# A graph-network kernel on one core: VectorE's bias addition to half of the dense rows, in four operations of 256 columns instead of one of 1024

### What does this kernel compute?

```python
h = relu(layernorm(x))
m = relu(concat(h[src], edge_attr) @ msg_w1 + msg_b1) @ msg_w2 + msg_b2
agg = segment_sum(m, dst, num_segments=100000)
u = relu(concat(h, agg) @ upd_w1 + upd_b1)
out = x + u @ upd_w2 + upd_b2
```

### Which lines change?

The one operation of 1024 columns becomes four operations of 256 (two tiles each). They stand between other operations: piece 0 after chunk 1 of the normalisations (tiles 4 to 7), piece 1 after chunk 2 (tile 8), piece 2 after output addition 2, piece 3 after the edge rows' addition. Each waits for the chunk whose tiles it changes. `v_c2` now counts four a group, and addition 0 waits for the first two pieces of its group, addition 1 for all four. For the first group the four pieces stand in one row before the loop. GpSimd's, TensorE's, ScalarE's and SyncE's lists are as before.

```diff
-            def with_c2(g, r):
-
-                dve.wait_ge(s_y, (Q - 1) * g + QV)
+            def with_c2(g, r, piece):
+
+                dve.wait_ge(s_y, (Q - 1) * g + piece // 2 + 1)
                 dve.wait_ge(s_w, W_LOADS)
-                plus_c2(nc.vector, xin[r][:, 0:4 * QV, :]).then_inc(v_c2, 1)
+                plus_c2(nc.vector, xin[r][:, 2 * piece:2 * piece + 2, :]).then_inc(v_c2, 1)
...
-                if q == 0:
-                    dve.wait_ge(v_c2, g + 1)
+                if q < QV:
+                    dve.wait_ge(v_c2, 2 * QV * g + 2 * q + 2)
```

More of the change, by code:

```diff
@@ L766, in _ @@
             last.then_inc(s_c2, 1)
-            with_c2(0, 0)
+            for piece in range(2 * QV):
+                with_c2(0, 0, piece)
             def add_out(g, r, q):
                 dve.wait_ge(p_out, Q * g + q + 1)
-                if q == 0:
-                    dve.wait_ge(v_c2, g + 1)
+                if q < QV:
+                    dve.wait_ge(v_c2, 2 * QV * g + 2 * q + 2)
                 if q >= 2:
@@ L819, in group @@
                     norm(g + 1, (k + 1) % R, 1)
+                    with_c2(g + 1, (k + 1) % R, 0)
                     norm(g + 1, (k + 1) % R, 2)
-                    with_c2(g + 1, (k + 1) % R)
+                    with_c2(g + 1, (k + 1) % R, 1)
                 add_out(g, k % R, 2)
+                if more:
+                    with_c2(g + 1, (k + 1) % R, 2)
                 if not more:
@@ L828, in group @@
                 if more:
+                    with_c2(g + 1, (k + 1) % R, 3)
                     add_out(g, k % R, 3)
```

### What did one profiled run look like?

One profiled execution on the slowest core, in us unless ns is written; L12 is line 12 of the kernel. 1 busy time (PEld: TensorE's weight loads), 2 busy tenths in 40 slices (PEclk: granted clock), 3 DMA queues, 4 the chain that ended last, 5 costly groups with the idle time before them and its releaser, 6 DMA issues.

```text
span 835.1 us, 15380 instructions
## 1 busy us (share of the span) xinstructions
PE 754.3 (90%) x4288; PEld 558.3 (67%) x4337; DVE 708.4 (85%) x2598; ACT 638.4 (76%) x1426; POOL 615.2 (74%) x598
## 2 busy tenths in 40 slices
PE   1399999999999988998989999899999999899992
PEld 1277767777667766765767776676677767667761
DVE  4699999999898979978978997888789989789961
ACT  0388888888877867886868887788778878688870
POOL 1777777777777777777777777777777777777742
PEclk9999999999999999999999999999999999999996
DMA  5436576665666665566556656656755665576421
GB/s 188 129 122 216 174 245 210 221 228 182 233 212 196 224 223 189 191 228 220 185 175 238 234 192 227 217 183 212 244 184 186 242 223 184 203 239 210 174 114 55
DMA packets 75204, 165.99 MB, mean 199 GB/s; under 512 B 39361, under 2 KB 46796, under 8 KB 62708
## 3 DMA queue, kind: packets, MB, share of 16 engines
q1 hardware_dynamic: 54558, 128.46, 43.3%
q0 software_dynamic: 18816, 36.12, 15.1%
q10 hardware_dynamic: 1750, 0.46, 0.2%
HBM read 90.58 MB, written 76.86 MB: 200 GB/s over the span
## 4 chain that ended last, share of the span: by engine, by line
POOL 51%; issue 27%; PE 13%; DMA 4%; DVE 2%; ACT 1%; POOLq 0%; DVEq 0%; SPq 0%
POOL out_dram L396 19%; POOL xd L391 18%; POOL xs L391 14%; PE bO L882 3%; PE bP L870 3%; PE bT L861 2%; DMA xd<-in_x_dram,in_idx 2%; PE bM L926 1%; PE bP L912 1%; DMA flat<-in_dst_dram 1%; PE bE L882 1%; DMA out_dram<-xin 1%; PE bP L915 1%; PE bM L928 1%; DVE st L561 1%
## 5 line engine op out<-in xcount | busy, mean ns | idle before, releaser
L391 POOL DMA_INDIRECT xd<-in_x_dram,in_idx x196 | 217.4, 1109 | 59.7 <-issue 59.7
L391 POOL DMA_INDIRECT xs<-in_x_dram,in_idx x196 | 196.5, 1003 | 75.1 <-issue 58.8
L396 POOL DMA_INDIRECT out_dram<-xd,row_idx x192 | 196.3, 1022 | 68.3 <-issue 57.5
L882 PEld LDWEIGHTS bO<-U,uT 128*128 128x128 f32 x1568 | 200.7, 194 | 26.0 <-issue 24.0
L882 PE MATMUL bO<-U,uT 128*128 128x128 f32 x1568 | 209.4, 277 | 0.0
L870 PE MATMUL bP<-hT,U1a 128*128 128x512 f32 x392 | 203.7, 601 | 0.0
L453 ACT ACTIVATE y<-xin,shift,rstd 128x128 f32<-128x128 f32 x343 | 158.4, 491 | 0.0
L561 DVE BATCH_NORM_STATS2 st<-xin 128x6 f32<-128x128 f32 x784 | 156.1, 282 | 0.0
L777 DVE TENSOR_TENSOR xin<-bO,xin 128x512 f32<-128x512 f32 x196 | 134.4, 686 | 21.2 <-PE bO L882 20.9
L861 PE MATMUL bT<-ident,y 128*128 128x128 f32 x784 | 121.2, 278 | 32.2 <-ACT y L453 31.1
L501 ACT ACTIVATE uT<-bP,c 128x512 f32<-128x512 f32 x196 | 133.4, 681 | 20.9 <-PE bP L870 20.9
(11 more groups left out here) (106 smaller groups left out, 927.1 us busy)
## 6 DMA issues: line engine op xcount, KB each, us to landing
xin<-in_x_dram SPq DMA_DIRECT2D x49, 1024.0 KB
out_dram<-xin SPq DMA_DIRECT2D x48, 1024.0 KB, 4.2
erow_dram<-xd SPq DMA_DIRECT2D x48, 256.0 KB
mask<-mask_dram SPq DMA_DIRECT2D x49, 128.0 KB
ea<-in_edge_attr_dram SPq DMA_DIRECT2D x49, 128.0 KB
xs<-in_x_dram,in_idx POOLq DMA_INDIRECT x196
xd<-in_x_dram,in_idx POOLq DMA_INDIRECT x196
out_dram<-xd,row_idx POOLq DMA_INDIRECT x192
```

The source lines that it names most:

```text
L391: pool.indirect_dma_start(t[:, c, :], None, x, bass.IndirectOffsetOnAxis(in_idx[:, g, n, c:c + 1], 0)).then_inc(s_src[g % R], 16)
L396: pool.indirect_dma_start(out, bass.IndirectOffsetOnAxis(table[:, g, c:c + 1], 0), xd[g % R][:, c, :], None, bounds_check=NODES - 1, oob_i ...
L882: last = mm(bank[:, c * D:(c + 1) * D], u[:, c, :], U2[:, :], start=not biased, stop=not biased or c == 3)
```

### How long did it take before?

| | |
|---|---|
| median of 3 runs | 838.06 us (835.86 to 842.51) |
| the profiled execution | 837.04 us |
| its span, first to last instruction | 835.1 us |
| mean granted TensorE clock | 0.986 of full speed |

### What was expected?

GpSimd's indirect DMAs, delayed by VectorE's bias additions, were taken as the bound. Saving 0.75 - 0.18 = 0.57 us a group over 44 groups gave 25.1 us off the 835.1 us span, forecasting 813 us, range 800 to 828.

### What happened to the run time?

Faster: a run takes 3.0% less time than it did.

The changed kernel is faster: a median of 811.90 us (810.78 to 812.94, 4 runs) against 837.14 us of the kernel before (four runs, with one more than the three above), a ratio of 0.9696 (95% interval 0.9664 to 0.9728). Its profiled execution took 812.64 us with a span of 811.0, 24.2 us less than the span before.

The account below looks back on a forecast made before the run.

Parts of the forecast that it names:

- The bound: GpSimd's indirect DMAs and their gaps set the end: 16.20 us a group against TensorE's 15.085.
- GpSimd's beat: On GpSimd, a gather starts every 1.24 us: 0.94 us of gather plus a 0.30 us gap.
- What holds a gather: VectorE's bias addition holds off GpSimd's gathers and scatters until it ends, costing 0.75 us a group.
- early point: Moment 0.12 us after a GpSimd indirect DMA's start, the only one said to be sensitive to VectorE's addition.
- VectorE's cost: Four pieces of about 0.41 us recorded length add 0.18 us a group on VectorE, hidden under 0.94 us free.
- The loss that pieces leave: GpSimd still loses 0.18 us a group to the four pieces, bounds 0 to 0.75.
- its formula: Random piece against GpSimd's beat: caught with 0.33 / 1.24, costing half its length; four pieces 0.18 us a group.
- The layout at 415 us: New VectorE order laid over the old trace there: the gather loses 0.12 us beside a normalisation, not 0.92.
- the row acts as one hold: Rival: piece, normalisation, piece hold GpSimd together for 0.92 us; gain 0 to 15 us, 823 to 838; chance 0.17.
- The rest: GpSimd's other loss, about 0.35 us a group, mostly small delays beside VectorE's normalisations.
- the sum: GpSimd gains 0.75 - 0.18 = 0.57 us a group, 25.1 us over 44 groups, giving 813 us.
- What would show it: Signs: few DMAs above 1.4 us, gather means near 0.98, groups at 15.6, landing waits 20 us or less.

Follow-up runs that it names:

- The reduction: Kernel before, with a maximum over the same 1024 columns (one SBUF input) in place of the bias addition to quarters 0 and 1: 799.21 us, ratio 0.9538.
- the run without additions: Kernel before, leaving out the bias addition for quarters 0 and 1 of all groups but the first: 798.23 us, ratio 0.9524.
- the extra sum: Kernel before plus one more 1024-column sum a group, two SBUF inputs into a scratch tile, behind output addition 3: 852.73 us, ratio 1.0158.
- the kernel with four pieces apart: Against the kernel before: four 256-column pieces, none beside a normalisation or another piece: 807.31 us, ratio 0.9645.
- the row of four additions: Kernel before with its 1024-column addition split in place into four 256-column operations in one row: 842.57 us, ratio 1.0042.
- the one moved addition: Kernel before with its unsplit 1024-column addition moved behind output addition 2: 823.68 us, ratio 0.9835.

### Why was the prediction right, and where not?

**The bound.** Right: GpSimd's beat set the end. With the additions gone its group fell to 15.32 us and the time to TensorE's pace.

**What holds a gather.** Right: an addition with two SBUF inputs, and only at the early point of GpSimd's instruction. The reduction, the run without additions and the extra sum show it. Of the two sentences that the prediction weighed from the Trainium skill, "SBUF — State Buffer", section "Who interferes with whom", the runs bear out the one on two SBUF inputs against an instruction that reads SBUF; the one by which a `tensor_tensor` stalls no DMA doesn't carry over to these indirect DMAs, which lost up to 0.92 us beside one. They also read row numbers from SBUF, and no run separates that reading from the writing of descriptors.

**VectorE's cost.** Right: pieces of 0.411 us (0.41 forecast), 0.19 us a group more (0.18), 8.7 us in all (9), hidden under idle time.

**The loss that pieces leave.** This step failed: the prediction said 0.18 us a group. In the changed kernel it is 0.31 (15.3 us less 0.5 beside the first group's pieces, over 48 groups). The number of catches is the one that its formula gives, 51 in these groups (48 x 4 x 0.33 / 1.24 = 51). The size of one is not: 14.8 / 51 = 0.29 us, where the formula took half of 0.33. The layout at 415 us assumed that a gather whose early point falls beside the fifth normalisation gets in before piece 1. The timelines at 556 us show one that does not:

```profile
555.13 1.20 DVE L705 TENSOR_SCALAR y<-xin,mean,rstd 128x128 f32<-128x128 f32 x4
556.16 0.41 DVE L233 TENSOR_TENSOR xin<-xin,c_rows 128x256 f32<-128x256 f32 x1
556.49 0.34 DVE L705 TENSOR_SCALAR y<-xin,mean,rstd 128x128 f32<-128x128 f32 x1
556.75 0.41 DVE L233 TENSOR_TENSOR xin<-xin,c_rows 128x256 f32<-128x256 f32 x1
...
558.02 0.68 DVE L831 TENSOR_TENSOR xd<-bE,xd 128x512 f32<-128x512 f32 x1
...
556.58 1.39 POOL L391 DMA_INDIRECT xd<-in_x_dram,in_idx  x1 [0.30 <-issue]
558.28 0.94 POOL L391 DMA_INDIRECT xd<-in_x_dram,in_idx  x1 [0.30 <-issue]
```

The early point is at 556.70, 0.05 us ahead of piece 1 (556.75). The gather gets in only when piece 1 ends at 557.16, and ends 0.81 us later at 557.97: 0.45 lost. In 18 of the 51 catches the early point lies from 0.05 us ahead to 0.05 us behind the start of a piece that follows a normalisation, and they lose 0.39 to 0.46 us each, about the whole piece. Where a piece follows another operation, such a point gets in: in the kernel with four pieces apart, 16 early points from 0.06 us ahead to 0.06 us behind a piece's start lose at most 0.04 us. One of them, with its early point at 557.41:

```profile
556.79 0.69 DVE L833 TENSOR_TENSOR xd<-bE,xd 128x512 f32<-128x512 f32 x1
557.40 0.41 DVE L233 TENSOR_TENSOR xin<-xin,c_rows 128x256 f32<-128x256 f32 x1
...
557.29 0.94 POOL L391 DMA_INDIRECT xd<-in_x_dram,in_idx  x1 [0.30 <-issue]
```

The rival "the row acts as one hold" is thus what happens in full for the row of four additions, but not for piece, normalisation and piece. In the changed kernel the early points that fell 0.09 to 0.13 us ahead of piece 0, inside the fourth normalisation, got in: eight, with at most 0.08 us lost. One is at 400.56:

```profile
400.68 0.41 DVE L233 TENSOR_TENSOR xin<-xin,c_rows 128x256 f32<-128x256 f32 x1
...
400.44 0.94 POOL L391 DMA_INDIRECT xd<-in_x_dram,in_idx  x1 [0.30 <-issue]
```

And the 12 that piece 0 caught got in at its end, with the fifth normalisation and piece 1 still to come. Why a piece holds some 0.1 us sooner behind a normalisation than behind another operation stays open.

**The rest.** Its 0.35 us a group was taken as fixed; it fell. Losses that end at no addition were 53.6 - 37.3 = 16.3 us and are 26.5 - 15.3 = 11.2. The two errors nearly cancel, and that the time came so close (811.9 us, 813 forecast) is in part luck: 0.53 us a group was gained (16.20 - 15.67), 0.57 forecast, and 44 x 0.53 = 23.6 us of the measured 24.2.

**What the sum didn't see.** It put the whole gain down to shorter pieces. The runs say that splitting in place gains nothing, a better place alone over half, and the two together the rest: where an addition falls in GpSimd's beat was taken as chance or from two places of the old trace, and by its place in VectorE's order much the same point recurs (in 20 of 49 groups with the one moved addition). What fixes it stays open.

**What would show it.** Long DMAs: right, none of 1.4 us or more after the start. VectorE's busy time, the pieces' length and GpSimd's groups (15.67, 15.6 forecast): right. Gather means near 0.98: 0.984 for the sources, 1.005 for the destinations. Waits for landings at 20 us or less: missed, 30.1.

### What carries over to other kernels?

When GpSimd's indirect DMAs set the pace, count the VectorE operations with two SBUF inputs beside them, and look for DMAs that end a fixed time after such an operation. Shorten these operations and set them apart with additions from PSUM or statistics, rather than with normalisations, behind which a piece lost more here; splitting them in place gained nothing. An engine at 74% busy can be the bound when a fixed gap stands ahead of each of its instructions.

### What did the runs show of the hardware?

An indirect DMA of 128 rows that nothing held took GpSimd 0.94 us (gather) or 0.98 us (scatter) and a gap of 0.3 us, in every kernel here. It was held off at a point 0.12 us after its start, by an addition with two SBUF inputs or a row of them without gaps, to that row's end. Behind a normalisation the hold took in points up to 0.05 us ahead of the addition's start; behind an addition from PSUM or statistics, points up to 0.06 us after it still got in. The additions themselves never grew: 1.204 to 1.230 us in all 49 before, though 15 of them began with a GpSimd instruction under way.
